# Graph layers on one core: each gather waits for the TensorE sums of the chunk whose ring place it takes

**Profile.** How to read it: one execution, slowest core, us unless ns; L and a number is a source line. 1 busy time by engine, 2 the same in 40 slices (tenths; PEclk the granted TensorE clock), 3 DMA queues, 4 the chain that set the end, 5 groups by cost and what they waited for, 6 DMA issues and landing times. The chain is left out here.

```text
span 1125.4 us, 33701 instructions
## 1 busy us (share of the span) xinstructions
PE 807.3 (72%) x13104; PEld 741.7 (66%) x13104; DVE 992.0 (88%) x2403; ACT 734.9 (65%) x2733; POOL 813.8 (72%) x811
## 2 busy tenths in 40 slices
PE   1666577888888888777773667777778776776775
PEld 0566356777878877776763667676767666775765
DVE  8999887999999998877774569999999999998997
ACT  2200335789888999777772457776777677766775
POOL 7377677677777777777754777777777777777771
PEclk9999876988898999888886789989998999999997
DMA  9985412222222222222223233445434443444333
GB/s 205 192 245 216 165 28 51 66 69 81 66 76 73 67 80 68 68 69 55 67 64 97 50 84 86 89 95 113 92 83 95 95 96 78 94 95 95 83 79 66
DMA packets 148546, 105.07 MB, mean 93 GB/s; under 512 B 115752, under 2 KB 128744, under 8 KB 147820
## 3 DMA queue, kind: packets, MB, share of 16 engines
q1 hardware_dynamic: 123032, 71.17, 23.1%
q0 software_dynamic: 25216, 32.50, 15.9%
q10 hardware_dynamic: 212, 0.42, 0.1%
HBM read 58.92 MB, written 45.11 MB: 92 GB/s over the span
## 5 line engine op out<-in xcount | busy, mean ns | idle before, releaser
L826 POOL DMA_INDIRECT c_rows<-table,k_row_i x394 | 380.4, 966 | 136.6 <-issue 119.8
L826 POOL DMA_INDIRECT k_rows<-table,k_row_i x346 | 350.1, 1012 | 114.4 <-issue 104.8
L885 PE MATMUL c_out<-k_wcat,c_uvt 128*128 128x64 f32 x1516 | 212.1, 300 | 72.9 <-ACT c_uvt L967 70.7
L885 PEld LDWEIGHTS c_out<-k_wcat,c_uvt 128*128 128x128 f32 x1516 | 206.2, 216 | 87.7 <-ACT c_uvt L967 56.3
L958 ACT ACTIVATE c_sum<-c_sum,k_xh 128x64 f32<-128x64 f32 x762 | 163.8, 307 | 141.3 <-DVE c_sum L1177 139.5
L1118 DVE TENSOR_SCALAR c_sel<-k_place,k_grid 128x512 bf16<-128x512 f16 (+1 forms) x788 | 244.9, 378 | 0.0
L859 PE MATMUL c_sum<-c_rows,c_sel 128*128 128x64 bf16 x4701 | 165.6, 200 | 46.7 <-DVE c_rows L1128 45.6
L859 PEld LDWEIGHTS c_sum<-c_rows,c_sel 128*128 128x128 bf16 x4701 | 162.1, 103 | 50.8 <-issue 50.6
L945 ACT ACTIVATE c_own<-k_xh 128x64 f32<-128x64 f32 x762 | 195.2, 388 | 0.0
L859 PE MATMUL c_sum<-c_yr,c_sel 128*128 128x64 bf16 x1567 | 175.1, 204 | 2.2 <-DVE c_lo L1148 2.2
L859 PE MATMUL c_sum<-c_rest,c_sel 128*128 128x64 bf16 x1567 | 174.1, 205 | 0.0
(11 more groups left out here) (209 smaller groups left out, 1197.0 us busy)
## 6 DMA issues: line engine op xcount, KB each, us to landing
table<-c_y SPq DMA_DIRECT2D x47, 384.0 KB
out<-c_y SPq DMA_DIRECT2D x47, 256.0 KB, 2.6
c_res<-in_x SPq DMA_DIRECT2D x46, 256.0 KB
c_rows<-table,k_row_i POOLq DMA_INDIRECT x394
k_rows<-table,k_row_i POOLq DMA_INDIRECT x346
table<-k_xh SPq DMA_DIRECT2D x1, 3640.0 KB
table<-k_xh SPq DMA_DIRECT2D x2, 1820.0 KB
table<-k_xh SPq DMA_DIRECT2D x1, 3575.0 KB
```

The costliest lines, as they stand in the source:

```text
L826: nc.gpsimd.indirect_dma_start(out=rows[:, b % RING, i], out_offset=None, in_=tables[l], in_offset=bass.IndirectOffsetOnAxis(ap=k.row_i[:, ...
L885: last = nc.tensor.matmul(out_bank(g)[:, n, :], uvt[:, g % 2, n, :], weights, start=True, stop=True)
```

**Timings so far.**

- time, median of 3 runs: 1131.6 us (1129.38 to 1132.03)
- the profiled execution: time, span: 1127.69 us, 1125.4 us
- GpSimd (POOL) busy: 813.8 us, 72%
- VectorE (DVE) busy: 992.0 us, 88%
- TensorE matmuls (PE) busy: 807.3 us, 72%
- ScalarE (ACT) busy: 734.9 us, 65%
- gathers of the first layer on line 826 (k_rows): 346, 350.1 us
- gathers of the second layer on line 826 (c_rows): 394, 380.4 us

**Task.**

```python
def _ngcf_conv(x, W1, W2, src, dst, n_nodes):
    ones = jnp.ones(src.shape[0], dtype=x.dtype)
    deg_out = jnp.clip(jax.ops.segment_sum(ones, src, num_segments=n_nodes), 1.0)
    deg_in = jnp.clip(jax.ops.segment_sum(ones, dst, num_segments=n_nodes), 1.0)
    norm = jax.lax.rsqrt(deg_out[src] * deg_in[dst])
    h_src = x[src]
    h_dst = x[dst]
    msg = (h_src @ W1 + h_src * h_dst @ W2) * norm[:, None]
    agg = jax.ops.segment_sum(msg, dst, num_segments=n_nodes)
    return x @ W1 + agg

h = _ngcf_conv(x, W1_1, W2_1, edge_src, edge_dst, n)
h = jax.nn.relu(h)
h = _ngcf_conv(h, W1_2, W2_2, edge_src, edge_dst, n)
return _layernorm(x + h, axis=-1)
```

**Modification.** TensorE increments its semaphore `summed` after each chunk and no longer after each batch. The gathers of both layers wait, one by one, until the same chunk of the batch that had the place in the ring is summed; in the first layer this takes the place of the wait for VectorE's `rows_scaled`. VectorE's own waits on `summed` name the same moments as before, counted in chunks.

```diff
             for b in range((BEGUN, 0)[l], BATCHES):
-                done(pool, rows_scaled if l == 0 else summed, b - RING + 1)
                 for i in range(BATCH[b]):
                     c = FIRST[b] + i
+                    if b >= RING:
+                        pool.wait_ge(summed, FIRST[b - RING] + i + 1)
                     nc.gpsimd.indirect_dma_start(out=rows[:, b % RING, i], out_offset=None, in_=tables[l],
...
-                    if i == BATCH[b] - 1:
-                        last.then_inc(summed, 1)
+                    last.then_inc(summed, 1)
                     if b in LOOKUPS and i < 3:
                         meet(LOOKUPS[b], 5 + i)
...
             def select(b):
-                done(dve, summed, b - 1)
+                done(dve, summed, FIRST[max(b - 1, 0)])
...
                 landed(dve, b)
-                done(dve, summed, b - 1)
+                done(dve, summed, FIRST[max(b - 1, 0)])
                 V.tensor_tensor(yr[:, j, 0:n], rows[:, b % RING, 0:n, 0:D], ...).then_inc(rows_scaled, 1)
...
-                dve.wait_ge(summed, ENDS[g] + 1)
+                dve.wait_ge(summed, FIRST[ENDS[g] + 1])
                 V.tensor_tensor(bank[:, 0:w], bank[:, 0:w], own_rows, ALU.add).then_inc(sums_made, 1)
```

**Estimate beforehand.** GpSimd was taken to set the pace where the change acts. The 1131.6 us before, plus 3.7 us for batch 13's later start, minus 0 us for the second layer, gave 1135.3 us, range 1131 to 1140 us.

**After the run.** Run time stayed within half a per cent, up by 0.32%.

| | before | after |
|---|---|---|
| time, median of 39 runs | 1131.69 us | 1135.62 us (+3.93) |
| ratio, with 95% interval | | 1.0032 [1.0023, 1.0040] |
| the profiled execution: time, span | 1127.69, 1125.4 us | 1132.35, 1129.6 us |

The change makes the kernel slower by 0.32%. Single executions scatter more than that (before from 1127.01 to 1135.57 us, after from 1129.38 to 1139.08), so the two traces say where the work moved, and the comparisons of many runs say by how much.

A forecast was written before the change was run, and what follows sets the result against it.

The forecast's parts named there:

- The second layer gains nothing: Second layer's gathers: none waits for a sum, so the looser wait has nothing to remove, 0 us.
- The delay of batch 13: First layer: batch 12 begins at 194.0 us, eight gathers bring batch 13 to 204.0, 3.7 us later than before.
- the delay stays: First layer after batch 13: TensorE is far enough ahead, and the 3.7 us delay remains in the total.
- way to the other side: Before first layer's end, TensorE and ScalarE slack or looser contention absorbs part: 1132 us; chance within 0.3% 0.42.
- The price of a wait: At the gathers: an added wait itself seems free, batch 12's first gather showing the usual 0.30 us of issue.

**Why the prediction was right.**

**The outcome.** Forecast were 1135.3 us, slightly slower, within 1131 to 1140; measured were 1135.62 us against 1131.69, ratio 1.0032 [1.0023, 1.0040].

**The main cause.** In the first layer a gather used to wait until VectorE had copied the rows of the place out, and now waits until TensorE has summed that chunk, which happens later. While the degree lookups still run, in the layer's first steps, the ring is full and GpSimd reaches the places too early: it stops for 2.7 us before batch 11 and 5.4 us before batch 12, where it had stopped once, for 3.2 us, before batch 13. Batch 13 begins at 204.74 us and not at 200.31. From there on GpSimd issues without a break, so the delay is carried on from gather to gather, and VectorE waits 40.5 us for rows instead of 32.5. With all of TensorE's signals and 620 of the 700 single waits kept, but the first layer's stricter wait put off until batch 18, where it stops no gather, the kernel took 0.9993 [0.9981, 1.0005] of the time before, so it is the stops that cost. With the stricter wait in batches 11 and 12 alone it took 1.0027 [1.0010, 1.0044] of it, and with the wait made one batch stricter still (the sum of the batch seven back, not eight), 1.0109 [1.0076, 1.0141].

**The second layer gains nothing.** The forecast counted 0 us, because the looser wait there had no stop to remove: its 394 gathers followed each other by issue time alone. The idle time before them was 136.6 us and is 136.0. The kernel with that looser wait and without the stops came out the same as before, so there is neither a gain nor a loss beyond its interval, -2.1 to +0.6 us. The 1.65 us by which the second layer is longer in the pair of traces is within the scatter: from its first gather to the end of the span it took 524.4 us before, 526.1 after, and 528.2 in that kernel without the stops, whose median was not above that of before.

**The delay of batch 13.** The forecast took the end of batch 4's first chunk from the trace before (193.75 us), added 0.27 us for the release and eight gathers, and came to 204.0 us, 3.7 us later than before. It was 204.74 us, 4.43 later. The release was 0.27 us, as assumed; the chunk ended at 194.10 us, and one of the eight gathers took 1.33 us instead of 0.94. The stop before batch 11 was left out of the reckoning, rightly: GpSimd had to wait for batch 4's chunk in any case. The chunk's 0.35 us are scatter and not an effect of the change: TensorE was behind by as much before GpSimd's first stop could have acted. Nearly the same delay could have been read one step further on. With the stricter wait only from batch 13 on, that batch alone stopped for 6.5 us, began at 204.58, and the time was 1.0036 [1.0021, 1.0051] of before. In the trace of the change batch 5's first chunk is summed at 203.62 us, so batch 13 could have begun at 203.9 at the earliest: without the two earlier stops the change would have gained at most 0.85 us.

**How much of it reaches the end.** The forecast said all of it. It is most: with the delay at 4.43 us the medians differ by 3.93, and with 15.3 us (the wait one batch stricter) by 11.6, that is 11.6 / 15.3 = 76%, though the interval of the latter is 8.6 to 15.9 us. In that trace 3.0 of the 15.3 us are regained by the last gather of the layer, and no stop was there to be shortened: the 290 gathers from batch 13 on were busy for 292.8 us instead of 295.8. In the trace of the change they were busy for 294.5 us, and 1.3 of the 4.4 us are regained; 2.55 us are left at the second layer's first gather. Which of 2.55 us (this pair of traces) and 3.93 us (the medians, interval 2.6 to 4.5 us) is nearer to what passes through the first layer stays open, since the second layer's length scatters by more than their difference. So the step "the delay stays" was too simple, and the larger delay (4.4 instead of 3.7) made up for some of it: the total was hit more closely than its parts, and that much of the hit is luck. The forecast's way to the other side, that part of the delay is taken up before the layer's end by slack of TensorE and ScalarE or by looser contention, happens to that extent, by the second of the two: GpSimd, which does not stop there, has shorter gathers.

**The price of a wait.** It was forecast as nothing, because a gather that had one showed the same 0.30 us of issue as its neighbours. With 620 single waits and 10 of the old kind, in place of 91, the time did not rise (-2.1 to +0.6 us for all together, so at most 0.6 us / 540 = 1 ns each, unless the looser order of the second layer gives as much back, which no run separates). The Trainium skill says on the page Perfetto Trace Analysis, in the section "DMA Instruction — SWDGE (GPSIMD)", that such an instruction is pushed into a hardware wait queue, where it waits for its semaphores, while the sequencer is free to decode the next one. The trace fits that, though it does not show the queue itself: 0.30 us before a gather with a wait that is met, 0.30 before one without.

**What to carry to other kernels.**

Before the wait of a ring is changed, list for every place the moment at which the producer arrives and the moments at which the old and the new condition hold; only places where a condition holds later than the producer arrives matter, here three (batches 11, 12 and 13 of the first layer) of the 91 batches that had a wait. If the producer is the engine that sets the pace from there on, most of a later start of it reaches the end of the kernel, and finer waits elsewhere give nothing back. In a table of waits look at the mean and the longest beside the total: 182 waits "for TensorE" of 62.9 us in all held 7.5 us of real waiting.

**What the runs showed of the hardware that was not expected.**

The gathers' own time depends on what VectorE has under way when they start. Usually a gather's row is 0.94 us. VectorE's operations on lines 1140, 1144 and 1148 have both inputs in SBUF, the on-chip memory. Of all 740 gathers on line 826 in the kernel before, 73 began with more than 0.14 us of such an operation left. 70 of them took longer than usual, each by what was left of the operation less 0.125 us, to within 0.01 us; the other three had begun at most 0.04 us after the operation, and took 0.94 us. Beside operations of lines 1212, 1213 and 1177, which are as long but have one input in PSUM, the memory of TensorE's sums, 112 gathers began with as much left, and none took longer (in the trace of the change 1 of 120 did). Such a place in the trace before, GpSimd and then VectorE:

```profile
230.20 1.43 POOL L826 DMA_INDIRECT k_rows<-table,k_row_i  x1 [0.30 <-issue]
```

```profile
229.54 0.67 DVE L1213 TENSOR_TENSOR c_uv<-c_sum,k_xh 128x512 f32<-128x512 f32 x1
230.14 0.67 DVE L1140 TENSOR_TENSOR c_yr<-k_rows 128x512 f32<-128x512 f32 x1
230.85 0.69 DVE L1144 TENSOR_TENSOR c_rest<-c_yr 128x512 f32<-128x512 f32 x1
```

Line 1140 has begun 0.06 us before the gather and ends at 230.81, 0.61 us after the gather's start; 0.61 - 0.125 = 0.485 us, and the gather took 1.43 - 0.945 = 0.485 us more than usual.

All that is above 0.945 us comes to 23.1 us in the first layer's gathers before and to 20.7 us with the wait one batch stricter; gathers that met an operation of those three lines hold 19.1 and 16.6 us of it. That is 2.5 us less, most of the 3.0 us that were regained there. The Trainium skill's page SBUF — State Buffer (the list "Reading the diagram") says that a VectorE operation with two SBUF inputs and a GpSimd operation that reads SBUF shut each other out for the whole instruction. The trace agrees where VectorE began first. The other way round it does not show it: eight operations of line 1140 that began up to 0.07 us after a gather took 0.69 to 0.72 us, against 0.67 to 0.69 for most others, and were not held for the gather's 0.94 us. No run here was made to test either.
